# Six blocks of two row tiles loaded in staged form and transposed by VectorE, and two changes of order

## What was changed

Blocks 4 to 9 of row tiles 0 and 1 are loaded a second time, in the staged form, into a buffer made of V and vec_bc (8 DMAs, 1.31 MB in all, issued behind the third streamed row tile). VectorE transposes one block of both tiles at a time (128x256) straight into head_LT, two steps ahead, and ScalarE scales it there in place. TensorE transposes only blocks 0 to 3 and the two mixed blocks 10 and 11, 12 fewer 128x128 transposes than before. In the head's last two steps TensorE does both for tile 0 and then both for tile 1, not tile by tile within each step. The layer norm's sums move on VectorE from before L(2)'s transpose to behind it and to between the three parts of L(2)'s low part; GpSimd's share starts once the first part is ready; the maximum with 0 moves from GpSimd into ScalarE's copy of the transposed h.

```diff
@@ -93,8 +93,8 @@
         stream = [prod[:, i, :] for i in (4, 3, 5)]
-        V = sb("V", [P, N])
-        vec_bc = sb("vec_bc", [P, N])
+        V_and_vec = sb("V_and_vec", [P, 2, N])
+        V, vec_bc = V_and_vec[:, 0, :], V_and_vec[:, 1, :]
         y_out = sb("y_out", [P, NT, F])
@@ -158,6 +158,7 @@
         late_stage_in = sem("late_stage_in")
+        side_in, side_turned = sem("side_in"), sem("side_turned")
         mix_in = [sem(f"mix_in{i}") for i in range(2)]
@@ -290,6 +291,13 @@
+            def load_side(m):
+                tile = adj[0:MAIN, :].rearrange("(b j k) n -> k j b n", b=GROUPS, j=G)[m]
+                for a in (0, 2, 1, 3):
+                    staged = V_and_vec[a * G:(a + 1) * G, m, 0:MAIN].rearrange("p (b c) -> p b c", b=GROUPS)
+                    sp.dma_start(staged, tile[:, :, a * SPAN:(a + 1) * SPAN]).then_inc(side_in, 16)
             def load_mix(m):
@@ -350,10 +358,14 @@
                 load_stream(n)
-            sp.wait_ge(T_made, NC + 1)
+                if n == 2:
+                    load_side(0)
+                    load_side(1)
+            sp.wait_ge(T_made, 3)
             sp.wait_ge(stage_cleared, 2)
...
             store_vector(0)
+            sp.wait_ge(side_turned, MIX - 4)
             broadcast_vector(0)
@@ -429,14 +441,13 @@
             pool.wait_ge(ln_mean, 1)
+            pool.wait_ge(Llo_ready, 1)
             nc.gpsimd.tensor_tensor(xc, y_out[:, :, :], mean_bc, ALU.subtract).then_inc(ln_step, 1)
...
             nc.gpsimd.tensor_tensor(h[:, :, :], xc, xc, ALU.mult).then_inc(ln_centered, 1)
-            nc.gpsimd.tensor_scalar(xc, xc, 0.0, None, ALU.max).then_inc(ln_step, 1)
             pool.wait_ge(small_in, 48)
...
                                     b_bc[:, :].unsqueeze(1).to_broadcast([P, NT, F]), ALU.add).then_inc(xb_ready, 1)
-            pool.wait_ge(ln_step, 2)
             pool.wait_ge(ln_rstd, 1)
@@ -490,7 +501,12 @@
                 kr = lanes(k)
-                nc.scalar.activation(head_LT[0:kr, k % 4, m0:m1, :], T[0:kr, m0:m1, (k % 4) * P:(k % 4 + 1) * P],
+                if 4 <= k < MIX:
+                    act.wait_ge(side_turned, k - 3)
+                    turned = head_LT[:, k % 4, m0:m1, :]
+                else:
+                    turned = T[0:kr, m0:m1, (k % 4) * P:(k % 4 + 1) * P]
+                nc.scalar.activation(head_LT[0:kr, k % 4, m0:m1, :], turned,
                                      ACT.Copy, scale=s[0:kr, k:k + 1]).then_inc(hd_scaled, 1)
@@ -523,8 +539,8 @@
             for k in range(2, NB):
-                if k >= 4 and k % 4 == 0:
-                    act.wait_ge(T_made, k // 4 + 2)
+                if k == MIX:
+                    act.wait_ge(T_made, 3)
                 for i in SUMMED.get(k, ()):
@@ -567,8 +583,6 @@
-            act.wait_ge(ln_sqrt_in, 1)
-            nc.scalar.activation(rstd[:, :], mean[:, :], ACT.Sqrt).then_inc(ln_sqrt, 1)
             act.wait_ge(LT_turned, 1)
@@ -578,6 +592,8 @@
             high_L2(1)
+            act.wait_ge(ln_sqrt_in, 1)
+            nc.scalar.activation(rstd[:, :], mean[:, :], ACT.Sqrt).then_inc(ln_sqrt, 1)
             act.wait_ge(mix_turned, 1)
@@ -588,7 +604,7 @@
             act.wait_ge(hT_made, 1)
-            nc.scalar.activation(hT, hT_ps, ACT.Copy).then_inc(hT_copied, 1)
+            nc.scalar.activation(hT, hT_ps, ACT.Relu).then_inc(hT_copied, 1)
             nc.scalar.activation(WT_twice, WT_ps, ACT.Copy).then_inc(hT_copied, 1)
@@ -703,6 +719,14 @@
                                            ALU.mult, ALU.add).then_inc(hd_Llo, 1)
+            def turn_side(k):
+                dve.wait_ge(side_in, 16 * 2 * GROUPS)
+                dve.wait_ge(hd_Llo, k - 2)
+                v.transpose(head_LT[:, k % 4, :, :].rearrange("p m (b j) -> p m b j", b=GROUPS),
+                            V_and_vec[:, :, 0:MAIN].rearrange("p m (b i k) -> p m b k i", b=GROUPS, i=G)[:, :, :, k, :]
+                            ).then_inc(side_turned, 1)
@@ -748,28 +772,29 @@
                     publish_vector(0, D[:, :])
-                    dve.wait_ge(x_in, 32)
-                    v.reduce_sum(mean[:, :], y_out[:, :, :], AX.X).then_inc(ln_sum, 1)
-                    dve.wait_ge(ln_sum, 1)
-                    v.tensor_scalar(mean[:, :], mean[:, :], 1.0 / F, None, ALU.mult).then_inc(ln_mean, 1)
                 summed = SUMMED.get(k, ())
...
                         low(i)
+                if 4 <= k + 2 < MIX:
+                    turn_side(k + 2)
                 head_low(k, 0, 2, k + 2)
...
-            dve.wait_ge(ln_centered, 1)
-            v.reduce_sum(mean[:, :], h[:, :, :], AX.X).then_inc(ln_var, 1)
-            dve.wait_ge(ln_var, 1)
-            v.tensor_scalar(mean[:, :], mean[:, :], 1.0 / F, EPS, ALU.mult, ALU.add).then_inc(ln_sqrt_in, 1)
             turn_tile(2, 0, LT2)
-            dve.wait_ge(ln_sqrt, 1)
-            rsqrt_newton(rstd[:, :], mean[:, :], ln_newton, 0)
-            dve.sem_inc(ln_rstd, 1)
-            turn_mix(2, 0)
+            dve.wait_ge(x_in, 32)
+            v.reduce_sum(mean[:, :], y_out[:, :, :], AX.X).then_inc(ln_sum, 1)
+            dve.wait_ge(ln_sum, 1)
+            v.tensor_scalar(mean[:, :], mean[:, :], 1.0 / F, None, ALU.mult).then_inc(ln_mean, 1)
+            def row_variance():
+                dve.wait_ge(ln_centered, 1)
+                v.reduce_sum(mean[:, :], h[:, :, :], AX.X).then_inc(ln_var, 1)
+                dve.wait_ge(ln_var, 1)
+                v.tensor_scalar(mean[:, :], mean[:, :], 1.0 / F, EPS, ALU.mult, ALU.add).then_inc(ln_sqrt_in, 1)
@@ -831,11 +856,16 @@
             v.tensor_tensor(LT2[:, 2 * P:3 * P], LT2[:, 2 * P:3 * P], t0_ident[:, :], ALU.add).then_inc(LT_ready, 1)
+            low_L2(0)
             times_vector(0, yv, 0, 1)
-            low_L2(0)
+            turn_mix(2, 0)
+            row_variance()
+            low_L2(1)
+            dve.wait_ge(ln_sqrt, 1)
+            rsqrt_newton(rstd[:, :], mean[:, :], ln_newton, 0)
+            dve.sem_inc(ln_rstd, 1)
+            low_L2(2)
             times_vector(0, yv, 1, 2)
-            low_L2(1)
-            low_L2(2)
             dve.wait_ge(Llo_ready, NC)
@@ -1060,7 +1090,7 @@
-            for k in range(NT):
+            for k in range(NT - 2):
                 if k == 1:
@@ -1079,14 +1109,19 @@
                             ins = three_passes(m, k, c0, c1, P)
-                    if k == NT - 1:
-                        ins.then_inc(U_done, 1)
-                    if k in (2, 6) and m == 0:
-                        pe.wait_ge(T_used, k // 4 + 1)
+                    if k == 6 and m == 0:
+                        pe.wait_ge(T_used, 1)
                         if k == 6:
                             pe.wait_ge(head_again, HEAD)
-                        transpose_piece(0, BLK[k // 4 + 1], 0)
-                        transpose_piece(1, BLK[k // 4 + 1], 1).then_inc(T_made, 1)
+                        transpose_piece(0, range(MIX, NB), 0)
+                        transpose_piece(1, range(MIX, NB), 1).then_inc(T_made, 1)
+            pe.wait_ge(lo_ready, lo_count(NT - 1))
+            pe.wait_ge(hd_Llo, NB + 1)
+            for m in range(HEAD):
+                for k in (NT - 2, NT - 1):
+                    for c0, c1 in CH:
+                        ins = three_passes(m, k, c0, c1, P)
+                ins.then_inc(U_done, 1)
...
                 pe.wait_ge(U_copied, 2)
```

## The computation

```python
def _laplacian(A):
    d = jnp.sum(A, axis=-1)
    dinv = 1.0 / jnp.sqrt(d)
    return A * dinv[:, None] * dinv[None, :]
def _poly(A, theta):                     # two terms: P = I + t0*A + t1*A@A
    t = jax.nn.sigmoid(theta)
    N = A.shape[-1]
    P = jnp.eye(N, dtype=A.dtype)
    seg = P
    for i in range(theta.shape[0]):
        seg = seg @ A
        P = P + seg * t[i]
    return P
def _L0_gnn_ref(x, A, theta, W, b, k):
    S = _laplacian(A)
    S = _poly(S, theta)
    S = _laplacian(S)
    rank = jnp.argsort(jnp.argsort(-S, axis=-1), axis=-1)
    mask = jnp.where(rank < k, jnp.float32(1.0), jnp.float32(0.0))
    S = S * mask
    x = S @ x
    return x @ W.T + b
h = jnp.maximum(_layernorm(x, axis=-1), 0.0)
x = x + _L0_gnn_ref(h, adj, L0_gnn_theta, L0_gnn_W, L0_gnn_b, 4)   # adj 1354x1354, x 1354x64
```

## Baseline

| | |
|---|---|
| time, median of 3 | 240.49 us (240.35 to 240.79) |
| the profiled execution | 240.68 us, span 238.9 us |
| TensorE matmul busy | 233.4 us (98%), granted clock 1.0 in all slices |
| VectorE busy | 190.5 us (80%) |
| ScalarE busy | 90.7 us (38%) |
| GpSimd busy | 70.0 us (29%) |
| chain that ended last | TensorE 82%, VectorE 9%, DMA 4% |
| DMA | 29.04 MB, mean 122 GB/s |

### One profiled run, no edit

The page is one execution under the profiler, slowest core; times in us unless marked ns, Lnnn a source line. Parts: engine busy times, 40 slices in busy tenths (PEclk is TensorE's granted clock), DMA queues, the critical chain, the costliest instruction groups (busy, mean ns, idle before and its releaser), DMA issues.

```text
span 238.9 us, 3420 instructions
## 1 busy us (share of the span) xinstructions
PE 233.4 (98%) x1197; PEld 199.4 (83%) x1197; DVE 190.5 (80%) x319; ACT 90.7 (38%) x192; POOL 70.0 (29%) x75
## 2 busy tenths in 40 slices
PE   6999999999999999999999999999999999999994
PEld 6888888878898889889889888988988988887894
DVE  1597979999935979969879979979978997929755
ACT  3796795295518026043426226225122522020000
POOL 3000005610022700000000770563267066261671
PEclk9999999999999999999999999999999999999999
DMA  5989804553992832999357202101000000000120
GB/s 187 420 310 313 184 23 130 144 115 111 340 343 82 240 122 92 279 259 321 79 171 184 35 22 74 19 16 38 0 22 16 7 11 22 11 16 5 25 65 9
DMA packets 23959, 29.04 MB, mean 122 GB/s; under 512 B 14931, under 2 KB 19346, under 8 KB 23946
## 3 DMA queue, kind: packets, MB, share of 16 engines
q1 hardware_dynamic: 22298, 27.14, 38.1%
q0 software_dynamic: 1648, 1.74, 3.0%
HBM read 28.16 MB, written 0.71 MB: 121 GB/s over the span
## 4 chain that ended last, share of the span: by engine, by line
PE 82%; DVE 9%; DMA 4%; issue 2%; ACT 1%; SPq 1%; DVEq 0%
PE U L1031 24%; PE U L1032 24%; PE U L1033 24%; DMA prod<-in_adj_dram 2%; PE U L1027 2%; PE U L1026 2%; DMA row_stage<-in_adj_dram 2%; DVE A_lo L673 1%; PE T L1005 1%; DVE V L722 1%; DVE L_hi L704 1%; DVE L_lo L701 1%; PE U L1039 1%; DVE A_lo L677 1%; PE U L1105 1%
## 5 line engine op out<-in xcount | busy, mean ns | idle before, releaser
L1031 PE MATMUL U<-A_hi,L_lo 128*128 128x512 f32 (+5 forms) x331 | 119.9, 363 | 0.3 <-ACT prod L567 0.3
L1033 PE MATMUL U<-A_hi,L_hi 128*128 128x512 f32 (+5 forms) x331 | 119.7, 362 | 0.0
L1032 PE MATMUL U<-A_lo,L_hi 128*128 128x512 f32 (+5 forms) x331 | 119.6, 362 | 0.0
L1031 PEld LDWEIGHTS U<-A_hi,L_lo 128*128 128x128 f32 (+1 forms) x331 | 60.8, 184 | 10.5 <-ACT prod L567 0.6
L1032 PEld LDWEIGHTS U<-A_lo,L_hi 128*128 128x128 f32 (+1 forms) x331 | 60.6, 183 | 9.8
L1033 PEld LDWEIGHTS U<-A_hi,L_hi 128*128 128x128 f32 (+1 forms) x331 | 60.5, 183 | 9.9
L460 POOL DMA_INDIRECT scrap<-g_scratch,scrap x24 | 28.5, 1186 | 84.7 <-DVE scrap L905 77.9
L505 ACT ACTIVATE LT<-LT,s 128x128 f32<-128x128 f32 x80 | 24.3, 389 | 36.1 <-DVE LT L722 36.1
L460 POOL DMA_INDIRECT h<-g_scratch,scrap x20 | 23.5, 1173 | 14.5 <-DVE scrap L905 9.6
L567 ACT ACTIVATE prod<-U 128x1354 f32<-128x1354 f32 (+1 forms) x10 | 12.9, 1294 | 38.0 <-PE U L1027 26.0
L826 DVE CUSTOM_DVE_ANT_0 prod<-prod,vec_bc 128x1354 f32<-128x1354 f32 (+1 forms) x15 | 23.4, 1557 | 1.9 <-DMA prod<-in_adj_dram 1.2
(11 more groups left out here) (153 smaller groups left out, 195.0 us busy)
## 6 DMA issues: line engine op xcount, KB each, us to landing
prod<-in_adj_dram SPq DMA_DIRECT2D x19, 677.0 KB, 5.1
row_stage<-in_adj_dram SPq DMA_DIRECT2D x32, 160.0 KB, 4.6
vec_bc<-vec_scratch SPq DMA_DIRECT2D x3, 677.0 KB, 3.8
row_stage<-in_adj_dram SPq DMA_DIRECT2D x2, 677.0 KB, 5.1
V<-in_adj_dram SPq DMA_DIRECT2D x2, 677.0 KB
prod<-in_adj_dram SPq DMA_DIRECT2D x2, 338.5 KB
row_stage<-in_adj_dram SPq DMA_DIRECT2D x32, 16.0 KB
scrap<-g_scratch,scrap POOLq DMA_INDIRECT x24, 2.4
```

Source lines behind the costliest of these rows:

```text
L1031: mm.matmul(o, lo, A_hi[:, k, c0:c1], start=(k == 0), stop=False)
L1032: mm.matmul(o, hi, A_lo[:, k, c0:c1], start=False, stop=False)
L1033: return mm.matmul(o, hi, A_hi[:, k, c0:c1], start=False, stop=False)
```

## A guess before measuring

TensorE was taken to bound the kernel. From 240.5 us, 1.9 us was subtracted for tile 2's earlier start and 2.6 us added for TensorE's waits in the head, giving 241.2 us, between 239.2 and 242.6.

## Timing with the edit

Change in run time: +1.5%.

The changed kernel takes 244.28 us (median of 4, 243.75 to 244.82) against 240.47 us of the kernel before on the same chip: a ratio of 1.015 (95% interval 1.0135 to 1.0166). It is slower by 3.8 us. Times are medians of all executions and ratios those of the fast ones, so the two can differ a little. The profiled execution took 244.82 us, its span is 242.8 us.

What follows compares the result with a forecast made beforehand.

Steps and rivals of the forecast that it cites:

- the time that the added loads hold up the last rows: DMA queue in the head: the side loads make the last row tiles land up to 2.7 us later.
- What is removed: TensorE in the head: twelve transposes fewer, about 1.5 us; with the closed gap, tile 2 starts at best 1.9 us sooner.
- the closed gap ahead of tile 2: Tile 0's last steps first let ScalarE copy its product while tile 1 multiplies, closing a gap of about 0.4 us.
- The price of the queue: Side loads of 1.31 MB cost about 4.7 us at about 280 GB/s; about 2 us was free from 16 to 25 us.
- The size of the waits: TensorE's waits in the head, from added VectorE and DMA queue work, were put at about 2.6 us.
- The turns: VectorE's added transposes of 256 columns in the head: about 0.52 us each, from 2.59 us for 1280 columns.
- five turns do not fit into VectorE's 1.2 us of idle time ahead of block 6: Five turns ahead of block 6's L_lo take 2.6 us, against about 1.2 us idle at 20 to 25 us.
- The first turn did wait for its data: The first turn, ahead of block 2's L_lo on VectorE, may wait for its data; no separate size given.
- the end moves with the start of tile 2: After tile 2 begins at 51.44 us nearly all that follows is TensorE's matmuls, so the end shifts with that start.
- L(2) was in time: L(2) comes earlier too, with the layer norm behind it, so it should not hold tile 2 up.

## Review

### Why the prediction was wrong

The prediction was 241.2 us, between 239.2 and 242.6 us, with slower as the likeliest outcome. The direction held, but the measured 244.28 us lies outside the range, and the loss is 3.8 us, not 0.7. Two steps failed: the time that the added loads hold up the last rows was put too low, and nothing was put for the tiles behind tile 2.

**The main cause** is the eight staged side loads, 1.31 MB in front of row tiles 5 to 11 in the DMA queue. Added alone to the kernel before, with nothing that uses them, they cost 4.7 us (245.17 against 240.47 us). Left out of the changed kernel, with zeros in their place, they give back all of the 2.8 us by which tile 2 starts late, but only 1.8 us of the time (242.44 us): the other 2.0 us lie mostly at tiles 4 and 5, where the changes of order cost time, as told below. The last row tiles land late; ScalarE sums row tile 10 before it scales block 6 of L, VectorE writes L_lo behind that, and TensorE stands. In the changed kernel row tile 10 was summed from 33.24 us on, not 29.74, and TensorE began block 6 at 36.45 us, not about 32.8.

**What is removed.** The prediction said that twelve transposes fewer on TensorE are worth 1.5 us and the closed gap ahead of tile 2 0.4 us. That held, nearly: the transposes gave about 1.3 us by TensorE's timeline, and the gap closed. Tile 2 still began 2.8 us later, since the waits of 3.96 us, and about 0.2 us to start again after each, outweigh them.

**The price of the queue: the term that was too small.** The prediction took 4.7 us of queue for the side loads, from a stretch at 134 GB/s with a share of 0.48, set 2 us of the queue's free time against it, and expected the last rows up to 2.7 us late. In stretches of one microsecond the loads had the full queue from about 11.7 to 17.1 us, 5.4 us, at some 245 GB/s where the plain rows go at 417 GB/s, and row tile 10 was 3.5 us late in the changed kernel, 4.3 us with the loads alone. So the loads took 0.7 us more than was put, and with them alone only 1.1 us of free time came back, not 2 (5.4 less 4.3). The stretch that gave the rate held one tile's four staged loads and hardly anything else, and in its busiest microsecond they moved 312 GB/s at a share of 0.94; why eight of them in a full queue go at 245 GB/s is open. The size of the waits followed: 2.6 us were put, 3.96 us were measured. The Trainium skill's page "SBUF — State Buffer", section "Door 1: The DMA port swizzle (why `[64,N]` ≈ `[32,N]`)", states that a transfer into partitions 0 to 31 reaches 8 of 16 ports and tends to about 218 GB/s, and one into all 128 to 436 GB/s. This case agrees with both roughly for the side loads and the plain rows (245 and 417 GB/s at a full queue): each staged load went into 32 partitions, and each plain one into 128. It does not for tile 2's four staged loads, whose 312 GB/s lie above 218: loads for different quarters of the partitions (0, 2, 1, 3 in turn) seem to have run side by side there, and the measurement decides. No run here held the length of the pieces fixed, so the ports as the reason are the page's rule and not shown.

**The turns**, VectorE's transposes of one block of both tiles. A turn was put at 0.52 us and took 0.63 us. With the side loads replaced by zeros and the turns kept, tile 2 began at 51.40 us against 51.44 us before: the turns ate what the fewer transposes and the closed gap gave. That five turns do not fit into VectorE's 1.2 us of idle time ahead of block 6 was forecast. The first turn did wait for its data, 2.17 us, as forecast; but that wait is not a cost of its own. With each turn moved behind its step's L_lo that wait went, the waits ahead of blocks 5 and 6 grew to 1.34 and 3.45 us, and the kernel took 246.40 us.

**Where it was wrong in kind.** The prediction said that the end moves with the start of tile 2, and it put nothing for the layer norm, moved behind L(2)'s first blocks, beyond tile 2 itself. L(2) was in time. But VectorE's later work, its passes over the vector and tile 3's transpose, now stands behind the layer norm's variance, GpSimd's share of it and the parts of L_lo. The passes free buffers; the next rows, and behind them in the queue the staged load of tile 4, wait for the second to the fourth of them. With both changes of order and no side loads and turns the kernel took 242.78 us, between 241.91 and 244.81; the fourth pass came 3.8 us later than before, tile 4's load was issued 3.8 us later, and TensorE waited 2.10 us ahead of tile 4, some 40 us behind the edited place. With the second pass alone put back early that load was issued only 0.6 us sooner; the wait ahead of tile 4 was gone, but there were waits of 0.29 and 0.19 us inside tile 2 and 0.63 us ahead of tile 5, and the kernel took 241.95 us, which is no gain clear of the noise. So the order costs some 1.4 us or more by itself, and how that divides between the passes, the layer norm and the queue is not shown. In the full change TensorE arrives at tile 4 late by itself, so less of it shows: about 0.9 us of the 3.6 us by which its work shifts. The last 0.3 us of the span lie behind TensorE's last tile and were not followed.

The parts do not add up, and need not: loads alone +4.7 us, order alone +2.3 us (at best +1.4), the whole +3.8 us. Each wait of TensorE hides lateness elsewhere.

### What to carry to other kernels

Price a new DMA by the rate of its own form at a full queue, not by the mean of a half-empty stretch, and then ask which load behind it in the queue gates an engine: here one row tile, 3.5 us late, held TensorE some 20 us behind the loads that delayed it. Price it in the amount that you add, too: four staged loads by themselves moved up to 312 GB/s, eight in a full queue 245. When work moves on an engine that is off the critical path, follow what its instructions free, buffers above all, to the transfers that wait for them, and find the last of the waits that a transfer stands behind: to bring an earlier one forward gained 0.6 us of issue here. A wait that is taken away is won only if no later one has the same source; look for the last wait of the chain first.

### What the runs showed of the hardware

The same 1.31 MB took the queue some 5.4 us at 245 GB/s as eight loads into 32 partitions each, in pieces of 1280 bytes, and ran at 421 to 425 GB/s as two loads into 128 partitions; the DMA share was 1.10 in the slow form and 1.02 in the fast one, so the share alone does not tell that the queue moves little over half as much.

GpSimd and VectorE seem to have held each other up. GpSimd's subtraction took 1.40 us before; in the changed kernel it runs against a pass of VectorE, and VectorE's third part of L_lo against GpSimd's last product (timelines of GpSimd and of VectorE, changed kernel):

```profile
50.00 2.53 POOL L445 TENSOR_TENSOR prod<-y_out,mean 128x704 f32<-128x704 f32 x1 [42.23 <-DVE L_lo L828]
...
57.34 1.37 POOL L452 TENSOR_TENSOR h<-prod,w 128x704 f32<-128x704 f32 x1 [1.72 <-DVEq L866]
```

```profile
57.35 1.64 DVE L828 TENSOR_TENSOR L_lo<-V_and_vec,L_hi 128x256 fp32r<-128x256 f32 x1
```

The subtraction took 2.53 us and ended 1.24 us behind the VectorE pass that ran from 49.73 to 51.29 us, and the L_lo part, 0.43 us before, 1.64 us, and ended 0.3 us behind GpSimd's instruction. The Trainium skill's page "SBUF — State Buffer", section "🔬 SBUF: two separate sides", says that the port pair which the two share is an exclusive lock held for a whole instruction, for one of VectorE's with two inputs in SBUF beside one of GpSimd's; by that rule one of them stands still while the other works, and these rows agree roughly. The same went on before, ahead of L(2), where the L_lo of two of the head's blocks took 1.92 us beside GpSimd's subtraction against 0.72 us in the changed kernel: the move took this hindrance from one place to another.

After a wait of 2.10 us, in an execution of the kernel with only the changes of order, the granted clock stood at 0.50, its lower level of 1.2 GHz, from 97 to 100 us, and the matmuls of 512 columns started 0.43 us apart and not 0.23. After 3.02 us of waiting in the run with only the side loads it stayed at 1.00. Executions of that kernel with only the changes of order differ by up to 2.9 us (241.91 and 244.81 us), more than the effects in question, and the clock is only a part of it: the execution of 242.78 us had a mean granted clock of 1.000, the one of 241.92 us 0.998.
